# Score products of two chunks interleaved over the two row halves of TensorE, in the third layer's attention

## What was changed

The three score products of an even chunk and the three of the next odd chunk are issued together, one of each in turn. The two kinds of product read different row halves of the array and write different PSUM banks. A pair is issued before the loop for chunks 0 and 1 and then at the end of every odd slot, after that slot's convolution and transposes, for the next two chunks, those of the next sequence included. It waits until both chunks of the pair before have been masked, where a chunk waited for the one two before it.

```diff
-            def scores(i, u, c):
+            def scores(i, u, first):
+
                 s = l2x
-                if c == 0:
+                if first == 0:
                     s.wait(e, "qM", i, u + 1)
                     s.wait(e, "kT", i, u + 1)
-                s.wait(e, "keep", i, NCH * u + c + 1 - 2)
-                group, block = place(c)
-                dims = slice(group * HG * HD, (group + 1) * HG * HD)
+                s.wait(e, "keep", i, NCH * u + first)
                 for n in range(CH):
-                    m = mm(quarter(c % 2, n), qM[dims, u, block + n].rearrange("p h r -> p (h r)"), kT2[dims, u, :])
-                m.then_inc(s["s_ps"], 1)
+                    for c in range(first, first + NG):
+                        group, block = place(c)
+                        dims = slice(group * HG * HD, (group + 1) * HG * HD)
+                        m = mm(quarter(c % 2, n), qM[dims, u, block + n].rearrange("p h r -> p (h r)"), kT2[dims, u, :])
+                        if n == CH - 1:
+                            m.then_inc(s["s_ps"], 1)
...
             queries_keys(0, 0)
+            scores(0, 0, 0)
             for s in range(OWN):
                 last = s == OWN - 1
                 for t in range(NCH):
-                    scores(*of(s), t)
                     for k in ATTEND.get(t, ()):
...
                     for at in lagged(s, t, PT_LAG):
                         turn_maps(*at)
+                    if t % NG == 1 and t + 1 < NCH:
+                        scores(*of(s), t + 1)
+                    elif t % NG == 1 and not last:
+                        scores(*of(s + 1), 0)
```

## The computation

```python
q = (x @ Wq).reshape(B, T, H, hd).transpose(0, 2, 1, 3)      # k and v alike; H = 16, hd = 8, T = 128
attn = jnp.einsum('bhqd,bhkd->bhqk', q, k) * scale
...                                                          # kernels: one 3x3 stencil per sequence and head
attn0 = jnp.where(mask, 0.0, attn).reshape(1, B * H, T, T)
attn = lax.conv_general_dilated(attn0, kernels, window_strides=(1, 1), padding=((1, 1), (1, 1)), feature_group_count=B * H, ...)
attn = jnp.where(mask, -jnp.inf, attn)
p = jax.nn.softmax(attn, axis=-1)
out = jnp.einsum('bhqk,bhkd->bhqd', p, v)
out = out.transpose(0, 2, 1, 3).reshape(B, T, D)
return out @ proj_W + proj_b
```

## The kernel as it stood

| what | value |
|---|---|
| time before, median of 3 runs | 653.27 us (652.45 to 662.5) |
| the profiled execution's own time | 664.0 us |
| its span, slowest of the 8 cores | 662.2 us (cores: 645.4 to 662.2) |
| TensorE busy (matmul), share of the span | 587.5 us, 89% |
| TensorE weight loads (overlap the matmuls) | 468.6 us, 71% |
| VectorE, ScalarE, GpSimd busy | 381.7, 283.6, 191.2 us |
| mean granted TensorE clock of the 8 cores | 0.892 to 0.929 |
| the changed stage on the slowest core | from the first score product at 396.2 us to about 503 us |

### Profiler output for the unedited kernel

How to read it: one execution, slowest core, us unless ns; L and a number is a source line. 1 busy time by engine, 2 the same in 40 slices (tenths; PEclk the granted TensorE clock), 3 DMA queues, 4 the chain that set the end, 5 groups by cost and what they waited for, 6 DMA issues and landing times.

```text
span 662.2 us, 12684 instructions; the slowest of 8 cores (645.4 to 662.2 us)
## 1 busy us (share of the span) xinstructions
PE 587.5 (89%) x4567; PEld 468.6 (71%) x4567; DVE 381.7 (58%) x1194; ACT 283.6 (43%) x670; POOL 191.2 (29%) x304
## 2 busy tenths in 40 slices
PE   3699889999975779898999869999999998789998
PEld 1467667778754678765899856676677776579897
DVE  5589678989847744495422225654645474673311
ACT  2277657778741534555211141322223113454443
POOL 4565374655220200017300132515001224340000
PEclk9799979999975988999555698989978899699999
DMA  5734533333101632540000080000000000000000
GB/s 143 199 99 111 146 83 90 92 87 86 35 2 52 191 97 80 161 128 1 1 0 1 0 244 12 0 1 1 0 1 1 8 2 1 0 1 1 1 9 8
DMA packets 40263, 36.10 MB, mean 55 GB/s; under 512 B 7773, under 2 KB 33829, under 8 KB 40074
## 3 DMA queue, kind: packets, MB, share of 16 engines
q1 hardware_dynamic: 39770, 34.94, 19.4%
q10 hardware_dynamic: 432, 0.36, 0.2%
HBM read 24.79 MB, written 0.26 MB: 38 GB/s over the span
## 4 chain that ended last, share of the span: by engine, by line
PE 52%; DVE 9%; ACT 3%; DMA 3%; issue 2%; POOL 1%; DVEq 0%; ACTq 0%; POOLq 0%
PE ps L1245 48%; PE ps L1249 3%; DMA arena<-bfly_dn_dram 2%; DMA arena<-bfly_up_dram 1%; DVE x L2458 1%; ACT arena L866 1%; DVE arena L2491 1%; DVE arena L2405 1%; DVE arena L2297 1%; ACT arena L837 1%; ACT arena L1032 0%; DVE st L2288 0%; POOL arena L2918 0%; DVE nmx L2103 0%; DVE smx L2098 0%
## 5 line engine op out<-in xcount | busy, mean ns | idle before, releaser
L1245 PE MATMUL ps<-arena 128*77 128x128 bf16 (+11 forms) x3500 | 432.0, 303 | 23.1 <-DVE smx L2174 3.7
L1245 PEld LDWEIGHTS ps<-arena 128*128 128x128 f32 (+7 forms) x3500 | 338.4, 159 | 88.9 <-issue 37.5
L837 ACT ACTIVATE arena<-ps 128x128 f32<-128x128 f32 (+6 forms) x199 | 67.8, 369 | 68.7 <-PE ps L1249 39.5
L915 ACT ACTIVATE arena<-ps 77x512 f32<-77x512 f32 x128 | 75.1, 592 | 36.8 <-PE ps L1245 35.4
L1249 PE MATMUL ps<-eye,arena 128*128 128x128 f32 (+1 forms) x326 | 64.1, 306 | 17.4 <-DVE arena L443 8.1
L1249 PEld LDWEIGHTS ps<-eye,arena 128*128 128x128 f32 (+1 forms) x326 | 41.0, 153 | 39.6 <-issue 27.2
L2174 DVE TENSOR_REDUCE smx<-ps 128x6 f32<-128x462 f32 (+1 forms) x96 | 52.0, 571 | 0.8
L449 POOL TENSOR_TENSOR veps<-mv,eps 128x2 f32<-128x2 f32 (+1 forms) x12 | 2.7, 225 | 135.3 <-DVE mv L437 135.3
L1226 ACT ACTIVATE arena<-ps,b 128x256 f32<-128x256 f32 x64 | 26.9, 471 | 25.4 <-PE ps L1245 25.0
L2564 DVE TENSOR_TENSOR arena<-ps,arena 128x384 f32<-128x384 f32 x24 | 13.4, 558 | 41.4 <-PE ps L1245 41.4
L1127 ACT ACTIVATE arena<-ps 128x336 f32<-128x336 f32 (+1 forms) x40 | 12.3, 351 | 48.5 <-PE ps L1249 48.5
(11 more groups left out here) (281 smaller groups left out, 746.7 us busy)
## 6 DMA issues: line engine op xcount, KB each, us to landing
arena<-arena SPq DMA_DIRECT2D x96, 64.0 KB, 2.0
arena<-arena SPq DMA_DIRECT2D x54, 57.8 KB
arena<-w_dram SPq DMA_DIRECT2D x8, 256.0 KB, 3.0
arena<-w_dram SPq DMA_DIRECT2D x1, 2048.0 KB, 10.6
arena<-bfly_up_dram SPq DMA_DIRECT2D x7, 256.0 KB, 3.0
arena<-bfly_dn_dram SPq DMA_DIRECT2D x7, 256.0 KB, 2.8
x<-x_dram SPq DMA_DIRECT2D x3, 512.0 KB, 6.8
arena<-wkv_dram SPq DMA_DIRECT2D x1, 1024.0 KB, 8.6
```

What stands on the lines that cost most here:

```text
L837: e.activation(out_, in_, ACT.Copy).then_inc(s[name], 1)
L915: e.activation(PT0[0:NT, b % 2, 4 * k:4 * k + 4, :].rearrange("p h q -> p (h q)"), ps[0:NT, st_bank(b, k), :], ACT.Exp, scale=HD ** -0.5). ...
L1245: return e.matmul(o_, lhsT, rhs, start=start, stop=stop)
```

## Measured

New time over old: 0.9899, so faster.

| | before | after |
|---|---|---|
| median of 6 runs | 657.69 us | 650.06 us |
| ratio of the times | | 0.9899, 95% interval 0.9851 to 0.9948 |
| the profiled executions: slowest core | 662.2 us | 648.8 us |
| TensorE busy, share of the span | 587.5 us, 89% | 563.2 us, 87% |

The kernel became 1.0% faster, 6.6 us of 657.7 (3.4 to 9.8 by the interval). The ratio goes by executions in the faster of the program's two states alone, so it is not the quotient of the two medians. The profile after is of core 0, 648.8 us. The 24.3 us less of TensorE's busy time in the table are not the work of the change alone: the two slowest cores ran at different mean granted clocks, 0.892 before and 0.908 after.

What follows compares the result with a forecast made beforehand. TensorE was taken to bound the changed stage. About 6 us from overlapping score products and 1 us from fewer gaps, with little cost for waits, were taken off 653.3 us: 646.5 us expected, between 640.5 and 652.5.

Steps and rivals of the forecast that it cites:

- TensorE bounds the stage: In the changed stage TensorE is busy 26.00 and 25.10 of 26 us, so shortening its queue shortens the kernel.
- The overlap term: Score products of two row halves partly run at once in the changed stage, saving about 6 us.
- The lower bound: Score-product weights load serially: 124 to 132 ns instead of 155 for 144 instructions, saving 3.3 to 4.5 us.
- the upper bound: Score products of the two halves overlap fully, loads too: half of 22.3 us, a gain of 11.2 us.
- The gaps: Entering score products every second slot drops 12 gaps of 0.17 us before loads: about 1 us, at most 2.
- the stricter wait for the masking: Should cost little: VectorE masks the odd chunk one slot before the next pair, with 12 us spare in 26.
- The other side: Halves do not overlap and 12 pairs each wait some 0.8 us for masking: 663 us; slower by over 2%, chance 0.03.
- lower the clock: A granted clock falling below 0.93 as the array gets denser could eat the gain; no size given.

## Afterwards

### Why the time fell by about what was forecast, and which steps were off

The forecast was 646.5 us, between 640.5 and 652.5, from 653.3 and a gain of 7 (which makes 646.3, a slip of 0.2). Measured were 650.06 us, 6.6 us less than before by the ratio 0.9899 (0.9851 to 0.9948). The direction and the size held, but by luck: two gains were put too low and a loss was left out, and the errors cancelled.

**The main cause.** Score products of the two row halves run at the same time once they are issued in turn. Twelve score instructions, two chunks, take 0.94 us, as six of one chunk took 0.93 before; over the kernel they went from 22.7 us of TensorE's busy time to 12.0, on cores at full granted clock in the stage. With order, PSUM banks and waits kept, but both chunks on one row half (which leaves the scores of the other heads out), twelve took 1.60 us, and the score products 20.4 us in all. So 8.4 of the 10.7 us are the overlap of the row halves, and the other 2.3 came with issuing score products in half as many groups (or with the alternation of the two banks within a group; no run takes these apart). The Trainium skill, in TensorEngine Tiling (Array Packing), Key Properties, says that "Different tiles can execute LdWeights and Matmul in parallel"; the trace agrees, with twelve loads in 0.75 us where six took 0.74.

**TensorE bounds the stage: right.** On cores at full granted clock the stretch from the first to the last exponential was 91.5 us before with TensorE busy for 89.69, and 84.6 after with TensorE busy for 79.44. What TensorE lost shortened it, less what came back as waits.

**The overlap term: the step that failed first.** The forecast put the gain between 3.3 to 4.5 us (weight loads one after another at 124 to 132 ns) and 11.2 us (full overlap), and took about 6. Measured are 8.4 us. The lower bound rested on reading the busy time of loads in a run of six on one row half as a price that loads must pay one by one. Loads of different halves overlap too. With the cheaper grouping the price of the score products fell by 10.7 us, close to the upper bound.

**The gaps: undersized.** The forecast took 1 us and allowed at most 2 for 12 fewer entries into score products, from a gap of 0.17 us before their loads. That gap is idle time of the loads; the products themselves had none before them. With both chunks on one half the pair took 1.60 us against two chunks of 0.93, so a group saved is 0.26 us, and over the kernel 2.3 us. (The two chunks that open the stage follow each other in both kernels, so that 11 groups are saved and not 12; and on one half that opening pair took 2.80 us, where it took 2.24 before.) The Trainium skill, in TensorEngine Tiling (Array Packing), Key Properties, also says that changing the tiling mode drains TensorE; the 0.26 us would fit such a cost, but these runs do not tell a drain from the filling of the pipeline.

**The waits: the step that failed second.** The forecast asked whether the stricter wait for the masking would hold TensorE, found VectorE early enough, and was right: on a core at full clock no wait of TensorE on the masking is listed between the first and the last exponential. It did not ask what the moved products had been covering. In every slot score products stood between the transposes of the slot before and the products with the values, and between the turned output and its projection. At the end of odd slots only, they no longer stand there in even-to-odd steps, and TensorE arrives before ScalarE has copied its input: 1.9 us in three places and 1.2 us in two. Another 0.6 us were lost at the start of the stage, where the first convolution waits for the first masking, and 0.2 us on a layer norm. Idle time from the first score product of the stage to its last exponential rose from 2.1 to 6.0 us. With the products with the values and the projection moved behind the convolution the five waits on ScalarE went and the stretch between the exponentials fell from 84.6 to 82.5 us, though waits on VectorE took part of their place.

**The sum.** The forecast had 6 us for the overlap, 1 for the gaps and nothing for waits; at full clock the runs show 8.4, 2.3 and a loss of 3.9, which is 6.8. The stretch from the first score product to the last exponential, with the same 495 instructions of TensorE before and after, became 6.9 us shorter. After the stage nothing changed at equal clock: 158.5 us from the last exponential to the end on a core at 0.96, before as after. The measured 6.6 us (3.4 to 9.8) agree.

**The other side.** The forecast's strongest way to a slower kernel, no overlap and a wait for masking in each pair, did not occur. The change did not lower the clock in the stage in the profiled executions: the eight cores had 0.93 to 1.00 there before and 0.96 to 1.00 after.

**What stays open.** A whole time also holds what the granted clock does elsewhere, and a change of 3 or 4 us in the stage can drown in that. With the pairs kept but issued chunk by chunk, the stage at a granted clock of 0.96 took 91.0 us, against 94.9 before and 88.0 with the alternation, yet the whole kernel was no faster than before (ratio 0.9975 to 1.007); the mean granted clock of its cores was 0.908, against 0.915 for the kernel before. With both chunks on one half the stage was 0.9 us shorter than before and the median of four executions 4.8 us longer. Why the clock differs is not shown, nor whether it had a part in the 6.6 us. The time up to the stage differs too, by 17.7 us between cores of one execution of the kernel before (387.7 to 405.4 us to the first exponential). The stage at equal clock is the better witness here.

### What to carry to other kernels

Products that contract over 64 rows can be worth issuing in turn on the two row halves, each into its own PSUM bank: here two cost the time of one, loads included, and even two groups issued one after the other on different halves gained a part of it (1.26 us a pair, against 0.94 in turn and 1.60 on one half). Before moving instructions of the busiest engine, look at what they stand between: they may be the cover under which another engine prepares the next operand. Compare a stage between cores at the same granted clock before believing the whole time.

### What was not expected of the hardware

Two groups of six score instructions on different row halves, issued one group after the other, took 1.26 us, less than the 1.60 of twelve on one half. The second group does not wait for its turn: in the single records of one core, in all eleven pairs at full clock, its first product starts 0.33 us behind the first group's, while three of the first group's six have yet to start, although all six stand ahead of it in the program. And a group of score products has a price of its own beside its instructions: six took 0.93 us and twelve on the same half 1.60, so six more cost 0.67 us, 112 ns each, and some 0.26 us belong to the group (0.93 - 0.67).
